# Rebuilding the chunk loop of a gated memory scan inside an eight-stage transformer kernel

## The chip, the cores and the metric

The kernel runs on one core of a Trainium2 chip, in one launch. The metric is the device time in microseconds (us). Names used below: PE is TensorE (matmuls; PEld its weight loads), DVE is VectorE, ACT is ScalarE, POOL is GpSimd, SP the DMA queue.

## What is computed

The input is 2048 tokens by 128 channels, eight sequences of 256. Four layers follow, each an attention part and a feed-forward part with a layer norm ahead and a residual behind. The change touches only the attention part of the last layer, a memory that is trained while it is read, over all 2048 tokens as one sequence in 32 chunks of 64:

```python
for c0 in range(0, S, CHUNK):
    g = _grad_fn(W_state, k[:, sl], v[:, sl]) * GRAD_SCALE   # grad of sum((silu(k W1') W2' - v)**2)
    gn = jnp.maximum(jnp.linalg.norm(g, axis=-1, keepdims=True), EPS)
    g = g * jnp.minimum(MAX_GRAD_NORM / gn, 1.0)
    # per token: Sm = et*Sm - tt*g ; Wm = (1-at)*Wm + Sm
    h = silu(einsum('btd,btod->bto', q[:, sl], W1t)); outs.append(einsum('bto,btpo->btp', h, W2t))
```

All tokens of a chunk take their gradient at the state of the chunk's start, so a chunk is a few small matmuls; the state at its end is needed before the next chunk can begin.

## The kernel before

Eight stages run one after the other, each in blocks with one hand-written instruction list for each engine and counting semaphores between them. Nothing is reordered by a scheduler: what stands behind a waiting instruction on its engine waits too. The stage of the change is `l3_scan` (tiles `l3s_`), between `l3_prepare` (`l3p_`) and `l3_output` (`l3o_`). Its loop runs over the 32 chunks, 32 channels (DM) by 64 tokens (CHUNK).

In chunk c PE makes `z` (layer 1 on the keys), ACT its tanh `e1`, DVE the doubled activation `hd` and its half `h`, PE `pred`, DVE the error `dp` and its square, PE `dh`, DVE `dz` and its square. PE sums squares over channels with a column of ones (L2012, L2015) and transposes `dz`, `dp` and `h` to token-major (`turned`). DVE forms the squared norm `gn` (L2125), takes its inverse root by an integer guess and two Newton-like steps of single columns (L2127 to L2142), copies the transposed tokens to `tok` (L2137) and writes three coefficient tiles, `dweC`, `dweE` and `dc`, which are gradient times root times a per-token factor. PE multiplies them with keys and activations (L2027, L2028); DVE adds the results to `base`, the decayed old states that POOL prepares, and so has the new state (L2160 for the C part of both layers, L2164 its transpose, L2166 for the E part). The reading side follows in the gaps: `y1` of the chunk before (three matmuls, L1983 to L1985), `h2` from it, `h2a` and `h2c` on POOL, `hh`, `m2`, then `y2` of two chunks before (three matmuls, L1992 to L1994), which ACT copies to `retr`. In PE's list `y1` and `y2` stand between `z` and `pred`:

```python
if 0 <= c - 2:
    o = c - 2
    pe.wait_ge(s["h2s_ready"], 2 * (o + 1))
    pe.wait_ge(s["m2_ready"], o + 1)
    nc.tensor.matmul(y2, state[:, o % 3, 1, 0, :], h2a[:, :], start=True, stop=False)
```

## Time and profile before

| what | value |
|---|---|
| median of 3 runs | 3252.93 us (3251.36 to 3253.91) |
| profiled execution, its own time | 3252.68 us |
| span of its instructions | 3250.9 us |
| busy PE, DVE, ACT, POOL in the span | 2952.7, 2280.7, 1423.9, 744.1 us |
| `l3_scan`, first to last instruction | 2794.9 to 3035.2 us |

The busy figures are of all eight stages. For one stage they say little: what counts there is a step that repeats 32 times and which instruction each of its waits ends on. Times below are from the start of the span.

### The profile page before, as it was taken

What the parts mean: (1) busy time and instruction counts of PE and PEld (TensorE: products, weight loads), DVE (VectorE), ACT (ScalarE), POOL (GpSimd) and SP (SyncE); (2) the same over time, 40 slices, a digit from 0 to 9 for tenths busy, and PEclk for the clock granted to TensorE, in tenths of its full rate; (3) what the DMA queues carried; (4) which work ended last, traced back from release to release, by engine and by line L of the source; (5) the groups of instructions that cost most, each with busy time, mean ns of one, the idle gap of its engine ahead of it and who ended that gap; (6) DMA issues with size and microseconds to landing.
All of it is one profiled execution on the core that took longest, in us unless ns stands there. A gap on an engine that the chain in (4) does not pass through costs nothing. (4 is left out here: it accounts for less than half of the span.)

```text
span 3250.9 us, 43246 instructions
## 1 busy us (share of the span) xinstructions
PE 2952.7 (91%) x15848; PEld 1835.6 (56%) x15848; DVE 2280.7 (70%) x4741; ACT 1423.9 (44%) x2563; POOL 744.1 (23%) x608
## 2 busy tenths in 40 slices
PE   5999999999987999999999999999997676766599
PEld 3666666666553555555555555555544343544488
DVE  5788888888426777777777777777745656766554
ACT  2666666666621444444444444444443302100253
POOL 1000000000000444444444444444452000244100
PEclk7999999999976999999999999999999767555599
DMA  4111212210013111011111111111101000000000
GB/s 93 25 40 36 50 26 50 50 26 21 2 44 80 27 39 35 18 40 40 39 40 40 40 39 27 40 29 24 39 1 35 0 7 3 1 1 1 17 1 14
DMA packets 40338, 95.83 MB, mean 29 GB/s; under 512 B 12296, under 2 KB 29374, under 8 KB 30398
## 3 DMA queue, kind: packets, MB, share of 16 engines
q1 hardware_dynamic: 40126, 93.06, 12.7%
q8 instruction: 126, 2.06, 0.3%
q14 instruction: 86, 0.70, 0.1%
HBM read 35.10 MB, written 7.34 MB: 13 GB/s over the span
## 5 line engine op out<-in xcount | busy, mean ns | idle before, releaser
L916 ACT ACTIVATE l1a_PT<-l1a_st 128x512 f32<-128x512 f32 x1024 | 596.5, 598 | 759.7 <-PE l1a_st L832 755.8
L933 DVE TENSOR_REDUCE l1a_m<-l1a_aux 128x1 f32<-128x512 f32 x1024 | 667.0, 684 | 125.3 <-PE l1a_aux L794 123.2
L441 DVE TENSOR_REDUCE l0s_mquad<-l0s_mx 128x1 f32<-128x512 f32 x1024 | 635.0, 682 | 170.1 <-PE l0s_mx L309 170.1
L883 POOL TENSOR_TENSOR l1a_acc<-l1a_acc,l1a_PT 128x1024 f32<-128x1024 f32 x224 | 569.6, 2543 | 680.6 <-ACT l1a_PT L916 680.6
L417 ACT ACTIVATE l0s_PT<-l0s_st 128x512 f32<-128x512 f32 x1024 | 528.6, 602 | 237.0 <-PE l0s_st L325 234.4
L845 PE MATMUL l1a_ov<-l1a_PT,l1a_V 128*64 128x512 f32 x2048 | 495.7, 605 | 0.0
L830 PE MATMUL l1a_st<-l1a_QA,l1a_KA 128*128 128x512 f32 x1024 | 447.0, 437 | 2.3 <-issue 2.3
L325 PE MATMUL l0s_st<-l_QS,l_KS 128*128 128x512 f32 x1024 | 438.2, 431 | 3.7 <-ACT l0s_PT L417 3.6
L309 PE MATMUL l0s_mx<-l_KS,l_QS 120*128 120x512 f32 x1024 | 415.6, 413 | 20.3 <-DMA l_KS<-qk_rows 20.3
L832 PE MATMUL l1a_st<-l1a_QB,l1a_KB 65*128 65x512 f32 x1024 | 405.3, 396 | 0.0
L794 PE MATMUL l1a_aux<-l1a_KA,l1a_QA 128*128 128x512 f32 x1024 | 398.5, 437 | 0.8 <-DVE l1a_lo L945 0.8
L309 PEld LDWEIGHTS l0s_mx<-l_KS,l_QS 120*128 120x128 f32 x1024 | 328.5, 321 | 64.1 <-DMA l_KS<-qk_rows 21.6
L981 DVE TENSOR_TENSOR l1a_acc<-l1a_acc,l1a_PT 128x1024 f32<-128x1024 f32 x224 | 272.5, 1216 | 90.9 <-ACT l1a_PT L916 90.9
L794 PEld LDWEIGHTS l1a_aux<-l1a_KA,l1a_QA 128*128 128x128 f32 x1024 | 200.7, 196 | 176.8 <-DVE l1a_m L933 82.0
L339 PE MATMUL l0s_ov<-l0s_PT,l_V 128*32 128x256 f32 x4096 | 274.1, 385 | 0.0
L325 PEld LDWEIGHTS l0s_st<-l_QS,l_KS 128*128 128x128 f32 x1024 | 195.3, 191 | 115.0 <-ACT l0s_PT L417 86.9
L845 PEld LDWEIGHTS l1a_ov<-l1a_PT,l1a_V 128*64 128x64 f32 x2048 | 124.3, 136 | 239.1 <-issue 177.3
L830 PEld LDWEIGHTS l1a_st<-l1a_QA,l1a_KA 128*128 128x128 f32 x1024 | 193.7, 189 | 109.3 <-issue 61.2
L872 POOL MEMSET l1a_KB<- 1x4096 f32 x1 | 3.5, 3504 | 949.0 <-POOLq L148 949.0
L832 PEld LDWEIGHTS l1a_st<-l1a_QB,l1a_KB 65*128 65x128 f32 x1024 | 193.6, 189 | 47.4 <-issue 13.5
L339 PEld LDWEIGHTS l0s_ov<-l0s_PT,l_V 128*32 128x32 f32 x4096 | 106.8, 109 | 103.8 <-issue 50.0
L968 DVE SCALAR_TENSOR_TENSOR top_X<-l1a_aux,l1a_rinv,top_X 128x128 f32<-128x128 f32 x256 | 71.8, 344 | 54.7 <-PE l1a_aux L817 54.7
(349 smaller groups left out, 2852.7 us busy)
## 6 DMA issues: line engine op xcount, KB each, us to landing
l1a_KA<-l1a_hi SPq DMA_DIRECT2D x32, 512.0 KB, 8.0
l_QS<-qk_rows SPq DMA_DIRECT2D x64, 192.0 KB
l_KS<-qk_rows SPq DMA_DIRECT2D x64, 192.0 KB
l1a_QA<-l1a_hi SPq DMA_DIRECT2D x16, 512.0 KB, 4.5
l1a_QA<-l1a_lo SPq DMA_DIRECT2D x16, 512.0 KB, 8.7
l1a_QB<-l1a_hi SPq DMA_DIRECT2D x16, 512.0 KB, 4.6
l1a_KB<-l1a_lo SPq DMA_DIRECT2D x16, 512.0 KB, 6.5
qk_rows<-l0s_hi SPq DMA_DIRECT2D x64, 64.0 KB, 6.9
```

The lines of the kernel that those rows point to most:

```text
L309: last = nc.tensor.matmul(o, q[:, tile, :], KS[r, h % BUF0, c * CW:(c + 1) * CW], start=True, stop=True)
L325: nc.tensor.matmul(st[:, b % ST0, :], KS[:, h % BUF0, kt * P:(kt + 1) * P], QS[:, h % BUF0, q:q + CW], start=True, stop=True).then_inc(st_ ...
L339: last = nc.tensor.matmul(ov[32 * q:32 * (q + 1), u % 2, :], V[:, u // 2, 2 * n + e, :], PT[:, (2 * r + e) % PT0, q // 2, at], start=(n == ...
L417: nc.scalar.activation(PT[:, g % PT0, b % 2, :], st[:, b % ST0, :], ACT.Exp).then_inc(exp_done, 1)
L441: nc.vector.tensor_reduce(mquad[:, u % 2, tile, g:g + 1], mx[:, n % MX0, :], axis=AX.X, op=ALU.max).then_inc(mx_free[n % MX0], 1)
L794: last = nc.tensor.matmul(o, QA[:, h % 3, q * P:(q + 1) * P], KA[:, h % 3, c * CW:(c + 1) * CW], start=True, stop=True)
L830: nc.tensor.matmul(st[:, u % ST1, :], KA[:, h % 3, kt * P:(kt + 1) * P], QA[:, h % 3, qc * CW:(qc + 1) * CW], start=True, stop=False)
L832: last = nc.tensor.matmul(st[:, u % ST1, :], KB[:, h % 2, kt * P:(kt + 1) * P], QB[:, h % 2, qc * CW:(qc + 1) * CW], start=False, stop=True)
L845: last = nc.tensor.matmul(ov[HD1 * (qc % 2):HD1 * (qc % 2) + HD1, qc // 2, :], V[:, h // 2 % 2, kt, HD1 * (h % 2):HD1 * (h % 2) + HD1], PT ...
L883: nc.gpsimd.tensor_tensor(acc[:, h % 2, 1, :], first, PT[:, g % PT_SLOTS, :], ALU.add).then_inc(added_pool, 1)
L916: nc.scalar.activation(PT[:, g % PT_SLOTS, (u % 2) * CW:(u % 2 + 1) * CW], st[:, u % ST1, :], ACT.Exp, scale=1.0 / float(np.sqrt(HD1))).th ...
L933: nc.vector.tensor_reduce(m4[:, b, q, c:c + 1], src, axis=AX.X, op=ALU.max).then_inc(aux_read, 1)
```

## The change

Nothing outside `l3_scan` changes, except that `state` has four buffers instead of three. Inside it:

- One coefficient tile `dwe` per chunk replaces `dweC`, `dweE` and `dc`. It is the smaller of root and a bound, times the gradient, read straight from PSUM. The per-token factors sit elsewhere: in `ktokC` and `ktokE` (keys scaled once before the loop), in the copies of `hd` that ACT writes to `tok` with a scale (`half`), in `ckq` (scaled by POOL in each chunk) and in `m2` (by `thM`).
- `h` is gone. `hd` has three buffers; its transpose `htok` is read by ACT, which also forms its squared norm `hn` with an accumulating Square. The squaring on POOL is gone.
- The inverse root is an integer guess and two quadratics `qa`, `qb` of the same `t`, then two products.
- The states of the layers are written apart: layer 1's C part first, right behind its own matmul `first_c` (`z` waits for it alone), layer 2's C part after `h2` and `m2`, the E parts of both in the next chunk between the two squarings, W2's transpose after `hd`.
- `y2` and `hh` run one chunk later and stand behind the transposes on PE; POOL does `base` and `ckq` ahead of `h2a` and `h2c`.

```diff
 NORM_SCALE = (2.0 * GRAD_SCALE) ** 2
-RSQRT_BITS, RSQRT_A, RSQRT_B = float(0x5F1FFFF9), 2.38924456 * 0.703952253, 0.703952253
+RSQRT_BITS, RSQRT_LEAD = float(0x5F375A00), 0.2740573528119397
+RSQRT_A = (-4.242039363890335, 5.2654562046628435)
+RSQRT_B = (-0.9034941036821542, 1.706815688486069)
+COEF_UNIT = RSQRT_LEAD / NORM_SCALE ** 0.5
...
@@ -1706,7 +1709,7 @@
...
-        T["state"] = sb("state", [DM, 3, 2, 2, DM])
+        T["state"] = sb("state", [DM, 4, 2, 2, DM])
...
@@ -1916,41 +1919,50 @@
...
+    hd = sb("hd", [DM, 3, CHUNK])
...
+    sq = sb("sq", [DM, 2, CHUNK])
+    tok = sb("tok", [CHUNK, 2, DM])
...
+    half = sb("half", [CHUNK, 2, NCH])
...
+    ktokC = sb("ktokC", [CHUNK, NCH, DM])
+    ktokE = sb("ktokE", [CHUNK, NCH, DM])
+    ckq = sb("ckq", [CHUNK, 2, CHUNK])
+    dwe = sb("dwe", [CHUNK, 4, 2, DM])
...
+    zp, dhb, turned, norms, upd_a, upd_b, y1b, hyb = [ps(f"bank{i}", [P, CW]) for i in range(8)]
+    z, pred, pn = zp[0:DM, 0:CHUNK], zp[0:DM, CHUNK:2 * CHUNK], zp[0:CHUNK, 2 * CHUNK:2 * CHUNK + 1]
...
+    tz, tp = turned[0:CHUNK, 0:DM], turned[0:CHUNK, DM:2 * DM]
...
+    first_c, second_c = upd_a[0:DM, 0:DM], upd_b[0:DM, 0:DM]
+    both_e = upd_b[0:DM, DM:3 * DM]
...
@@ -1966,206 +1978,224 @@
...
+        pe.wait_ge(s["second_coef"], o + 1)
+        pe.wait_ge(s["ckq_done"], o + 1)
...
+        nc.tensor.matmul(y1, state[:, o % 4, 0, 0, :], T["qA"][:, at(o)], start=True, stop=False)
+        nc.tensor.matmul(y1, state[:, o % 4, 0, 1, :], T["qC"][:, at(o)], start=False, stop=False)
+        nc.tensor.matmul(y1, dwe[:, o % 4, 0, :], ckq[:, o % 2, :], start=False, stop=True
                          ).then_inc(s["y1_full"], 1)
...
+        pe.wait_ge(s["hd_ready"], c + 1)
...
+        nc.tensor.matmul(pred, state[:, c % 4, 1, 0, :], hd[:, c % 3, :], start=True, stop=True
+                         ).then_inc(s["pred_full"], 1)
...
+        nc.tensor.transpose(htok, hd[:, c % 3, :], ident[0:DM, 0:DM]).then_inc(s["htok_full"], 1)
...
+        nc.tensor.matmul(dh, W2[:, c % 2, :], dp[:, :], start=True, stop=True).then_inc(s["dh_full"], 1)
...
+            pe.wait_ge(s["second_coef"], c)
+        nc.tensor.transpose(tp, dp[:, :], ident[0:DM, 0:DM])
...
+        nc.tensor.matmul(pn, sq[:, 1, :], ones[0:DM, 0:1], start=True, stop=True).then_inc(s["pn_full"], 1)
...
+        nc.tensor.matmul(zn, sq[:, 0, :], ones[0:DM, 0:1], start=True, stop=True).then_inc(s["zn_full"], 1)
+        nc.tensor.transpose(tz, dz[:, :], ident[0:DM, 0:DM]).then_inc(s["turned_full"], 1)
...
+        pe.wait_ge(s["tok_done"], 3 * min(c + 1, NCH))
...
+            pe.wait_ge(s["m2_ready"], o)
+        nc.tensor.matmul(hh, hd[:, o % 3, :], h2[:, :], start=True, stop=True).then_inc(s["hh_full"], 1)
...
         pe.wait_ge(s["h2s_ready"], 2 * (o + 1))
         pe.wait_ge(s["m2_ready"], o + 1)
...
+        nc.tensor.matmul(y2, state[:, o % 4, 1, 0, :], h2a[:, :], start=True, stop=False)
+        nc.tensor.matmul(y2, state[:, o % 4, 1, 1, :], h2c[:, :], start=False, stop=False)
+        nc.tensor.matmul(y2, dwe[:, o % 4, 1, :], m2[:, :], start=False, stop=True).then_inc(s["y2_full"], 1)
...
+        pe.wait_ge(s["first_coef"], c + 1)
+        nc.tensor.matmul(first_c, ktokC[:, c, :], dwe[:, c % 4, 0, :], start=True, stop=True
+                         ).then_inc(s["first_full"], 1)
+        pe.wait_ge(s["tok_done"], 3 * (c + 1))
+        pe.wait_ge(s["second_coef"], c + 1)
...
+            pe.wait_ge(s["ends_done"], c)
+        nc.tensor.matmul(second_c, tok[:, 0, :], dwe[:, c % 4, 1, :], start=True, stop=True)
+        nc.tensor.matmul(both_e[:, 0:DM], ktokE[:, c, :], dwe[:, c % 4, 0, :], start=True, stop=True)
+        nc.tensor.matmul(both_e[:, DM:2 * DM], tok[:, 1, :], dwe[:, c % 4, 1, :], start=True, stop=True
+                         ).then_inc(s["upd_full"], 1)
         @block.scalar
...
         nc.scalar.activation(e1[:, :], z, ACT.Tanh, scale=0.5).then_inc(s["e1_done"], 1)
...
+        act.wait_ge(s["htok_full"], c + 1)
+        nc.scalar.activation(hsq[:, :], htok, ACT.Square, scale=0.5, accum_out=hn[:, :]).then_inc(s["tok_done"], 1)
...
+        for i in range(2):
+            nc.scalar.activation(tok[:, i, :], htok, ACT.Copy, scale=half[:, i, c:c + 1]).then_inc(s["tok_done"], 1)
...
         @block.gpsimd
...
+        pool.wait_ge(s["hd_ready"], c + 1)
+        link(nc.gpsimd.tensor_tensor(rest[:, :], rest[:, :], hd[:, c % 3, :], ALU.mult))
+        nc.gpsimd.tensor_tensor(slope[:, :], rest[:, :], sig[:, :], ALU.add).then_inc(s["slope_done"], 1)
...
+            pool.wait_ge(s["ends_done"], c)
...
+        link.open(nc.gpsimd.tensor_scalar(base[:, 0, :, :], now[:, :, 1, :], T["C0"][:, end(c)], 1.0,
+                                          ALU.mult, ALU.mult))
+        link(nc.gpsimd.tensor_scalar(base[:, 1, :, :], now[:, :, 0, :], T["A"][:, end(c)], 1.0,
+                                     ALU.mult, ALU.mult))
+        nc.gpsimd.tensor_tensor(base[:, 1, :, :], base[:, 1, :, :], base[:, 0, :, :], ALU.add
+                                ).then_inc(s["base_c"], 1)
+        nc.gpsimd.tensor_scalar(base[:, 2, :, :], now[:, :, 1, :], T["E0"][:, end(c)], 1.0,
+                                ALU.mult, ALU.mult).then_inc(s["base_e"], 1)
...
+        nc.gpsimd.tensor_scalar(ckq[:, c % 2, :], T["CKQ"][:, at(c)], thU[:, c:c + 1], 1.0,
+                                ALU.mult, ALU.mult).then_inc(s["ckq_done"], 1)
...
         nc.gpsimd.tensor_tensor(h2a[:, :], h2[:, :], T["A"][:, at(o)], ALU.mult).then_inc(s["h2s_ready"], 1)
         nc.gpsimd.tensor_tensor(h2c[:, :], h2[:, :], T["C0"][:, at(o)], ALU.mult).then_inc(s["h2s_ready"], 1)
...
         @block.vector
...
+by_end = [T[n][0:CHUNK, :].rearrange("p (c t) -> p c t", t=CHUNK)[:, :, CHUNK - 1] for n in ("C", "E")]
...
+link.open(nc.vector.scalar_tensor_tensor(thC[:, :], T["theta"][:, :], COEF_UNIT, by_end[0],
+                                         op0=ALU.mult, op1=ALU.mult))
...
+link.open(nc.vector.tensor_scalar(half[:, 0, :], thC[:, :], 0.5, None, ALU.mult))
...
+for kt, th in ((ktokC, thC), (ktokE, thE)):
+    link.open(nc.vector.tensor_tensor(kt[:, :, :], T["ktok"][:, :, :],
+                                      th[:, :].unsqueeze(2).broadcast_to([CHUNK, NCH, DM]), ALU.mult))
+dve.wait_ge(s["dve_order"], link.count)
...
+        nc.vector.scalar_tensor_tensor(hd[:, c % 3, :], e1[:, :], 1.0, z, op0=ALU.add, op1=ALU.mult
+                                       ).then_inc(s["hd_ready"], 1)
...
+            nc.vector.transpose(W2[:, c % 2, :], state[:, c % 4, 1, 0, :]).then_inc(s["w2_done"], 1)
...
+        nc.vector.tensor_tensor(sq[:, 1, :], dp[:, :], dp[:, :], ALU.mult).then_inc(s["dp_squared"], 1)
...
+            nc.vector.tensor_tensor(state[:, c % 4, :, 1, :], base[:, 2, :, :],
+                                    both_e.rearrange("p (l d) -> p l d", l=2), ALU.add).then_inc(s["ends_done"], 1)
...
+        nc.vector.tensor_tensor(dz[:, :], dh, slope[:, :], ALU.mult).then_inc(s["dz_ready"], 1)
...
+        nc.vector.tensor_tensor(sq[:, 0, :], dz[:, :], dz[:, :], ALU.mult).then_inc(s["dz_squared"], 1)
+        dve.wait_ge(s["pn_full"], c + 1)
+        dve.wait_ge(s["tok_done"], 3 * c + 1)
+        link(nc.vector.tensor_scalar(side[:, :], pn, hn[:, :], EPS3 ** 2 / NORM_SCALE, ALU.mult, ALU.max))
+        dve.wait_ge(s["zn_full"], c + 1)
+        link(nc.vector.scalar_tensor_tensor(gn[:, :], zn, T["k2"][:, c:c + 1], side[:, :],
+                                            op0=ALU.mult, op1=ALU.add))
...
+        link(nc.vector.scalar_tensor_tensor(t, r0, gn[:, :], r0, op0=ALU.mult, op1=ALU.mult))
+        link.open(nc.vector.scalar_tensor_tensor(qa, t, RSQRT_A[0], t, op0=ALU.add, op1=ALU.mult))
...
+        link.open(nc.vector.scalar_tensor_tensor(qb, t, RSQRT_B[0], t, op0=ALU.add, op1=ALU.mult))
...
+        link(nc.vector.scalar_tensor_tensor(rough, qa, RSQRT_A[1], r0, op0=ALU.add, op1=ALU.mult))
+        link(nc.vector.scalar_tensor_tensor(root, qb, RSQRT_B[1], rough, op0=ALU.add, op1=ALU.mult))
+        dve.wait_ge(s["turned_full"], c + 1)
+        for i, (grad, done) in enumerate(((tz, "first_coef"), (tp, "second_coef"))):
+            nc.vector.scalar_tensor_tensor(dwe[:, c % 4, i, :], root.broadcast_to([CHUNK, DM]), 1.0 / COEF_UNIT,
+                                           grad, op0=ALU.min, op1=ALU.mult).then_inc(s[done], 1)
...
+        dve.wait_ge(s["first_full"], c + 1)
...
+        nc.vector.tensor_tensor(state[:, new, 0, 0, :], base[:, 1, 0, :], first_c, ALU.add
+                                ).then_inc(s["first_done"], 1)
...
+            dve.wait_ge(s["h2s_ready"], 2 * o)
...
+        nc.vector.scalar_tensor_tensor(m2[:, :], hh, thM[:, o:o + 1], T["C"][0:CHUNK, at(o)],
+                                       op0=ALU.mult, op1=ALU.mult).then_inc(s["m2_ready"], 1)
...
+        dve.wait_ge(s["upd_full"], c + 1)
+        nc.vector.tensor_tensor(state[:, (c + 1) % 4, 1, 0, :], base[:, 1, 1, :], second_c, ALU.add
+                                ).then_inc(s["second_done"], 1)
```

PE's list around the two reads, in a chunk of the steady part, before (L1983 to L1985 are `y1`, L1992 to L1994 `y2`, L1997 `pred`, L2002 `dh`):

```order
L1973 MATMUL l3s_bank<-l3a_k,l3a_state 32x64
L1983 MATMUL l3s_bank<-l3a_qA,l3a_state 32x64
L1984 MATMUL l3s_bank<-l3a_qC,l3a_state 32x64
L1985 MATMUL l3s_bank<-l3a_CKQ,l3s_dc 32x64
L1992 MATMUL l3s_bank<-l3s_h2a,l3a_state 32x64
L1993 MATMUL l3s_bank<-l3s_h2c,l3a_state 32x64
L1994 MATMUL l3s_bank<-l3s_m,l3s_dc 32x64
L1997 MATMUL l3s_bank<-l3s_hd,l3a_state 32x64
L2002 MATMUL l3s_bank<-l3s_dp,l3a_W 32x64
```

and in the changed kernel (L1994 to L1996 `y1`, L2002 `pred`, L2008 `htok`, L2014 `dh`, L2021 `zn`, L2022 `tz`, L2029 `hh`):

```order
L1985 MATMUL l3s_bank<-l3a_k,l3a_state 32x64
L1994 MATMUL l3s_bank<-l3a_qA,l3a_state 32x64
L1995 MATMUL l3s_bank<-l3a_qC,l3a_state 32x64
L1996 MATMUL l3s_bank<-l3s_ckq,l3s_dwe 32x64
L2002 MATMUL l3s_bank<-l3s_hd,l3a_state 32x64
L2008 MATMUL l3s_bank<-top_ident,l3s_hd 64x32
L2014 MATMUL l3s_bank<-l3s_dp,l3a_W 32x64
L2017 MATMUL l3s_bank<-top_ident,l3s_dp 64x32
L2019 MATMUL l3s_bank<-top_ones,l3s_sq 64x1
L2021 MATMUL l3s_bank<-top_ones,l3s_sq 64x1
L2022 MATMUL l3s_bank<-top_ident,l3s_dz 64x32
L2029 MATMUL l3s_bank<-l3s_h,l3s_hd 64x64
```

The three matmuls of `y2` have left the place between `y1` and `pred`; they now follow `hh` behind `tz`.

DVE's list from the squared norm to the first coefficients, before:

```order
L2125 SCALAR_TENSOR_TENSOR l3s_gn<-l3s_bank,l3a_k,l3s_side 64x1
L2127 TENSOR_SCALAR l3s_r<-l3s_gn 64x1
L2129 TENSOR_SCALAR l3s_gn<-l3s_gn 64x1
L2130 TENSOR_SCALAR l3s_gn<-l3s_gn 64x1
L2132 SCALAR_TENSOR_TENSOR l3s_r<-l3s_r,l3s_gn 64x1
L2133 SCALAR_TENSOR_TENSOR l3s_r<-l3s_r 64x1
L2137 COPY l3s_tok<-l3s_bank 64x96
L2139 SCALAR_TENSOR_TENSOR l3s_r<-l3s_r,l3s_gn 64x1
L2140 SCALAR_TENSOR_TENSOR l3s_r<-l3s_r 64x1
L2141 SCALAR_TENSOR_TENSOR l3s_r<-l3s_r 64x1
L2142 TENSOR_SCALAR l3s_r<-l3s_r 64x1
L2143 TENSOR_SCALAR l3s_dweC<-l3s_tok,l3s_r,l3s_thC 64x64
```

and in the changed kernel, up to layer 1's state (L2178):

```order
L2160 SCALAR_TENSOR_TENSOR l3s_gn<-l3s_bank,l3a_k,l3s_side 64x1
L2163 TENSOR_SCALAR l3s_r<-l3s_gn 64x1
L2164 SCALAR_TENSOR_TENSOR l3s_r<-l3s_r,l3s_gn 64x1
L2165 SCALAR_TENSOR_TENSOR l3s_r<-l3s_r 64x1
L2167 SCALAR_TENSOR_TENSOR l3s_r<-l3s_r 64x1
L2169 SCALAR_TENSOR_TENSOR l3s_r<-l3s_r 64x1
L2170 SCALAR_TENSOR_TENSOR l3s_r<-l3s_r 64x1
L2173 SCALAR_TENSOR_TENSOR l3s_dwe<-l3s_r,l3s_bank 64x32 x2
L2178 TENSOR_TENSOR l3a_state<-l3s_base,l3s_bank 32x32
L2186 SCALAR_TENSOR_TENSOR l3s_h<-l3s_e,l3s_bank 32x64
```

Eleven instructions from L2125 up to the one that writes `dweC` have become seven up to `dwe`; the copy of `tok` is off DVE, and one state addition follows.

POOL's list from the end of `slope` on, before:

```order
L2061 TENSOR_TENSOR l3s_sq<-l3s_h 32x64
L2067 TENSOR_TENSOR l3s_h2a<-l3s_h,l3a_A 32x64
L2068 TENSOR_TENSOR l3s_h2c<-l3s_h,l3a_C 32x64
L2074 TENSOR_SCALAR l3s_base<-l3a_state,l3a_C 32x64
L2075 TENSOR_SCALAR l3s_base<-l3a_state,l3a_A 32x64
L2076 TENSOR_SCALAR l3s_base<-l3a_state,l3a_E 32x64
L2078 TENSOR_TENSOR l3s_base<-l3s_base 32x64
```

and in the changed kernel (L2103 is `ckq`):

```order
L2088 TENSOR_TENSOR l3s_slope<-l3s_rest,l3s_sig 32x64
L2093 TENSOR_SCALAR l3s_base<-l3a_state,l3a_C 32x64
L2095 TENSOR_SCALAR l3s_base<-l3a_state,l3a_A 32x64
L2097 TENSOR_TENSOR l3s_base<-l3s_base 32x64
L2099 TENSOR_SCALAR l3s_base<-l3a_state,l3a_E 32x64
L2103 TENSOR_SCALAR l3s_ckq<-l3a_CKQ,l3s_thU 64x64
L2110 TENSOR_TENSOR l3s_h2a<-l3s_h,l3a_A 32x64
L2111 TENSOR_TENSOR l3s_h2c<-l3s_h,l3a_C 32x64
```

The two products `h2a` and `h2c` moved from ahead of the bases to behind them and `ckq`, which is new; the square of `h` (L2061) is gone.

## Rows read from the trace of the kernel before

**Rows 1.** Busy us of each engine, then PEclk, in two stretches.
```profile
...
2750.00:2790.00 40.00, 40.00 (x225) 31.32 (x223) 32.41 (x19) 6.38 (x6) 0.00 (x0) 0.50 0.00 1
2800.00:3020.00 220.00, 152.90 (x1099) 105.11 (x1099) 145.09 (x802) 18.93 (x89) 103.47 (x327) 0.50 0.00 1
...
```

**Rows 2.** Waits in 2800:3020: us in total, times, longest.
```profile
...
PE l3s_bank L2027 <- DVE l3s_dweC L2143: 56.4, 30, 2.4
...
```

**Rows 3.** One tile, all its instructions: duration min/median/max, first and last start.
```profile
...
L2101 DVE SCALAR_TENSOR_TENSOR l3s_dp<-l3s_bank,l3a_v x32: 211/213/213, 2797.2 to 3026.1; 32x64 f32<-32x64 f32 x32
L2104 DVE TENSOR_TENSOR l3s_sq<-l3s_dp x32: 211/214/265, 2797.4 to 3026.4; 32x64 f32<-32x64 f32 x32
...
```

**Rows 4.** Timeline of one chunk, from its first matmul: start, duration.
```profile
...
2905.23 0.42 PE L1973 MATMUL l3s_bank<-l3a_k,l3a_state 32*32 32x64 f32 x2
...
2905.44 0.41 PE L1983 MATMUL l3s_bank<-l3a_qA,l3a_state 32*32 32x64 f32 x2
...
2905.92 0.21 DVE L2092 SCALAR_TENSOR_TENSOR l3s_hd<-l3s_e,l3s_bank 32x64 f32<-32x64 f32 x1 [0.42 <-ACT l3s_e L2038]
...
2906.35 0.41 PE L1992 MATMUL l3s_bank<-l3s_h2a,l3a_state 32*32 32x64 f32 x2
...
2907.25 0.41 PE L1997 MATMUL l3s_bank<-l3s_hd,l3a_state 32*32 32x64 f32 x2
...
2907.71 0.21 DVE L2101 SCALAR_TENSOR_TENSOR l3s_dp<-l3s_bank,l3a_v 32x64 f32<-32x64 f32 x1 [1.36 <-PE l3s_bank L1997]
...
```

**Rows 5.** Timeline of the chunk before it, up to its last update.
```profile
...
2901.27 0.37 DVE L2117 TENSOR_TENSOR l3s_sq<-l3s_dz 32x64 f32<-32x64 f32 x1
...
2901.70 0.37 PE L2015 MATMUL l3s_bank<-top_ones,l3s_sq 32*64 32x1 f32 x2
...
2902.20 0.21 DVE L2125 SCALAR_TENSOR_TENSOR l3s_gn<-l3s_bank,l3a_k,l3s_side 64x1 f32<-64x1 f32 x1
2902.45 0.14 DVE L2127 TENSOR_SCALAR l3s_r<-l3s_gn 64x1 int32<-64x1 int32 x1
...
2902.75 0.21 DVE L2132 SCALAR_TENSOR_TENSOR l3s_r<-l3s_r,l3s_gn 64x1 f32<-64x1 f32 x1
...
2903.96 0.14 DVE L2142 TENSOR_SCALAR l3s_r<-l3s_r 64x1 f32<-64x1 f32 x1
2904.14 0.30 DVE L2143 TENSOR_SCALAR l3s_dweC<-l3s_tok,l3s_r,l3s_thC 64x64 f32<-64x64 f32 x1
...
2904.50 0.31 PE L2027 MATMUL l3s_bank<-l3s_dweC,l3a_ktok 64*32 64x32 f32 x2 [1.85 <-DVE l3s_dweC L2143]
...
2904.96 0.21 DVE L2160 TENSOR_TENSOR l3a_state<-l3s_base,l3s_bank 32x64 f32<-32x64 f32 x1
...
```

**Rows 6.** Timeline of the first chunk.
```profile
...
2794.86 1.28 ACT L2038 ACT_TABLE_LOAD   x1 [3.32 <-PEq L1764]
...
2798.18 0.27 DVE L2117 TENSOR_TENSOR l3s_sq<-l3s_dz 32x64 f32<-32x64 f32 x1
...
```

**Rows 7.** Timeline, GpSimd alone, in the chunk of group 5.
```profile
...
2901.25 0.31 POOL L2068 TENSOR_TENSOR l3s_h2c<-l3s_h,l3a_C 32x64 f32<-32x64 f32 x1
...
2901.56 0.43 POOL L2074 TENSOR_SCALAR l3s_base<-l3a_state,l3a_C 32x64 f32<-32x64 f32 x1
...
2902.09 0.43 POOL L2075 TENSOR_SCALAR l3s_base<-l3a_state,l3a_A 32x64 f32<-32x64 f32 x1
...
2902.61 0.43 POOL L2076 TENSOR_SCALAR l3s_base<-l3a_state,l3a_E 32x64 f32<-32x64 f32 x1
...
2903.01 0.32 POOL L2078 TENSOR_TENSOR l3s_base<-l3s_base 32x64 f32<-32x64 f32 x1
...
```

**Rows 8.** Timeline of VectorE in the preparation.
```profile
...
2787.63 1.21 DVE L1901 TENSOR_TENSOR l3p_d<-l3a_ktok 64x1024 f32<-64x1024 f32 x1
...
```

**Rows 9.** Timeline of the scan's end.
```profile
...
3034.98 0.21 ACT L2044 ACTIVATE l3a_retr<-l3s_bank 32x64 f32<-32x64 f32 x1 [1.98 <-PE l3s_bank L1994]
...
```

**Rows 10.** One line in 2642:2650, where PEclk passes from half to full.
```profile
...
L1330 PE MATMUL l2f_po<-l2f_ew,top_xnT x8: 592/1061/1222, 2642.4 to 2647.9; 128*128 128x512 f32 x8
...
```

255 lines of the change are left out of this document (93 added, 162 removed).

## The prediction

> **What bounds the kernel now.** I read the timeline of the scan first, then the waits, then the windows. The tile `dp` is written once a chunk, 32 times, first at 2797.2 and last at 3026.1 [rows 3]: 31 steps in 228.9 us. The first step has no `y2`, which is worth 0.90 (below), so a steady step is (228.9 + 0.9) / 31 = 7.41 us. It runs from `sq` at 2901.27 through the state at 2904.96 [rows 5], `z` at 2905.23 and `pred` at 2907.25 to `dp` at 2907.71 [rows 4], and from there over `dh` and `dz` to the next `sq`. The reader is to see one ring: `z`, tanh, `hd`, `pred`, `dp`, `dh`, `dz`, its square, norm, root, coefficients, update, `z`. No engine is full: of 220 us PE is busy 152.9 and DVE 145.1 [rows 1]. PE's longest wait is for DVE's coefficient tile, 56.4 us in 30 chunks [rows 2]. One stretch of the ring is no data dependence: `hd` starts at 2905.92 and is 0.21 long, but `pred`, which reads it, starts at 2907.25, because `y1` (from 2905.44) and `y2` (from 2906.35) stand ahead of it on PE [rows 4]. So each us taken off the ring is worth 31, as long as nothing off the ring becomes late.
>
> **The change part by part**, us per chunk. "z+" counts from the start of `z`, 2905.23.
>
> A. `y2` leaves the place ahead of `pred`: it held PE from 2906.35 to 2907.25 [rows 4], so -0.90. `pred` then starts at z+1.12; `hd` ends at z+0.90, so `y1` is the cover still on the path. `y2` and `hh` go behind `tz`, under the root. From the starts of before the order `zn`, `tz`, `hh`, `y2`, `first_c` needs about 1.6 behind `zn`, and the coefficients come 1.86 behind it (0.41 + 1.22 + 0.23, below). They stay hidden with 0.26 to spare; beyond that each 0.1 late costs 3.1 us.
>
> B. `dp` comes 0.90 earlier, and its square can meet POOL's `slope`, a two-input product. That a DVE product of two SBUF tiles slows beside one on POOL is in the rows: the square of `dz` took 0.37, started at 2901.27 while `h2c` ran from 2901.25 to 2901.56 [rows 5, 7], the square of `dp`, same shape, 0.21 [rows 3]. POOL's `slope` should end near z+2.0, the square start at z+1.82. Between 0 and +0.14; I take +0.07.
>
> C. The square of `dz` no longer meets `h2c` but the first base product. In the first chunk, beside just that, it took 0.27 [rows 6], against 0.37 in the steady part: -0.10, bounds 0 and -0.16.
>
> D. `gn` waits now for the copy of two columns and `side`: it starts 0.50 behind `zn` (2901.70 to 2902.20), while `zn` itself takes 0.37 and a reader follows 0.04 later [rows 5]. The copy goes and the norm of `dp` is taken before `dz`: 0.41, so -0.09 (0 if `side` stays late).
>
> E. The root: from `gn` to the first coefficients 1.94 (2902.20 to 2904.14). A dependent step costs 0.25 behind a 0.21 operation (`gn` to the guess) and 0.18 behind a 0.14 one (2903.96 to 2904.14) [rows 5]. New: `gn` 0.25, guess 0.18, `t` 0.25, `qa` 0.18 (`qb` rides behind it), `rough` 0.18, `root` 0.18: 1.22, so -0.72, bounds -0.65 and -0.75.
>
> F. `dweC` starts 0.36 ahead of its matmul (2904.14 to 2904.50) [rows 5]. `dwe` of one layer has half the elements and reads PSUM; nearest are a column at 0.14 and 32x64 at 0.21, so 0.18 and 0.05 to reach PE: -0.13, bounds -0.10 and -0.16.
>
> G. The update: from its first matmul to `z` 0.73 (2904.50 to 2905.23) [rows 4, 5]. One matmul stands ahead of the first state instead of two, but three follow that PE must finish before `z`: -0.09, bounds 0 and -0.12.
>
> At nothing: ACT's Square and two scaled copies (busy 18.9 of 220 us [rows 1], done before `hh`); the E states, which take the slot of `h2` between the squarings; `h2`, `m2` and layer 2's state, which DVE does between `z` and tanh. If that cover were gone, each is 0.2.
>
> Sum: -0.90 + 0.07 - 0.10 - 0.09 - 0.72 - 0.13 - 0.09 = -1.96. A step becomes 5.45; bounds 5.23 (all low ends) and 5.90 (all high ends). 31 steps: 169.0 instead of 228.9, so -59.9.
>
> Once per run: DVE scales the keys for all chunks before the first tanh may start: two products of 64x1024 at 1.21 [rows 8] and seven short ones, about 3.6; the activation table's load of 1.28 [rows 6], which the tanh waited for until now, hides 1.2 of it: +2.4. At the end `dp` to the last `retr` was 3034.98 + 0.21 - 3026.1 = 9.1 [rows 3, 9]; now three rounds drain instead of two, and `h2a` waits for the `y2` before it: I count 9.8, +0.7.
>
> Total: -59.9 + 2.4 + 0.7 = -56.8. Against the profiled run's own 3252.68 (span 3250.9; the median, 3252.93, is the same) that is 3195.9 us. The bounds of a step give 3189 to 3210.
>
> [...] For the product of B the row shows 0.37 against 0.21. [...]
>
> **Rivals.**
> 1. *POOL becomes the ring.* `h2` now waits for `h2c` of the same round, `h2c` stands behind three bases and `ckq`, these wait for the E states, and `y1` waits for `h2`. From the E states on: base 0.40, base 0.52, sum 0.31, base 0.40, `ckq` 0.40, `h2a` and `h2c` 0.31 each, by the spacings and durations of [rows 7]: 2.65. `h2` to `y1` 0.25, `y1` to `pred` 0.91, to `dp` 0.46 [rows 4], its square and the E states 0.65, two hand-overs 0.14: 2.41. The ring is 5.06, 0.39 below the forecast. For it: three of these have a second operand now, and `ckq` has 64 partitions. If each of the four took 0.60 instead of 0.43, the ring is 5.74: +9, 3205.
> [...]
> [...]
> 4. *Slower.* The one mechanism: POOL's scaled products with a second operation. They lie four times in ring 1, so that ring is 5.06 + 4x with x us more for each. The time of before is reached at a step of (228.9 - 3.1) / 31 = 7.28, so x = 0.56, products of 0.99. At 1.2 each: a step of 8.14, +27, 3280. The row has 0.43 for the one-operation form [rows 7]; nothing shows more.
> 5. *It does nothing*: a wait that I overlooked keeps the step at 7.3, 3250. PE's list speaks against it: `y2` is no longer ahead of `pred`.
>
> **How the numbers follow.** Forecast (3189 to 3210, likeliest 3195.9) 0.66; rival 1 beyond that 0.11, rival 2 0.06, rival 3 0.10, rival 5 0.02, rival 4 0.03, gains smaller still for causes unseen 0.02. The range reaches from 3185 to 3215: the forecast's bounds, a piece of rival 1 above and of a partly risen clock below; it leaves out rivals 2 to 5. Faster by over 0.2% (6.5 us, about what a measurement can tell here) 0.95, within 0.2% 0.02, slower 0.03.
>
> **What would show it.** Starts of `dp` 5.45 apart; `pred` right behind the third matmul of `y1`, 1.1 behind `z`; `gn` to first coefficients 1.2; `y2` under the root, with PE idle behind it until the coefficients; PEclk 0.50. [...]

## The result, and the profile after

The changed kernel takes 3203.57 us (median of 4 runs, 3197.06 to 3204.99) against 3252.74 of the kernel before (3251.36 to 3253.91, 4 runs): a ratio of 0.9845, 95% interval 0.9828 to 0.9862, 49 us less. The forecast was 3195.9 us in a range from 3185 to 3215, so the range holds the time, and the gain came out 8 us smaller than forecast.

All profiles are compared by one number that does not depend on what the stages outside the scan took: the distance from one `dp` to the next. Here is the tile `dp` after, as in [rows 3]: duration minimum, median and maximum, first and last start.

```profile
...
L2141 DVE SCALAR_TENSOR_TENSOR l3s_dp<-l3s_bank,l3a_v x32: 211/212/213, 2799.6 to 2974.9; 32x64 f32<-32x64 f32 x32
...
```

From 2799.6 to 2974.9 are 175.3 us, 5.655 a step instead of 7.385. The time goes as follows.

| part | before | after | difference | forecast |
|---|---|---|---|---|
| 31 steps | 228.9 | 175.3 | -53.6 | -59.9 |
| first `z` to first `dp` | 2.3 | 4.2 | +1.9 | +2.4 |
| first `z` against the span's start | 2794.9 | 2795.4 | +0.5 | 0 |
| last `dp` to the end of the last `retr` | 9.1 | 11.4 | +2.3 | +0.7 |
| behind the scan | 215.7 | 216.9 | +1.2 | 0 |
| span | 3250.9 | 3203.2 | -47.7 | -56.8 |

Two of the four terms outside the steps are the change's own. The 0.5 ahead of the scan and the 1.2 behind it are not: the same code there moved by several us from run to run (the first `dp` stands between 2793.4 and 2800.4 in the profiles of this case).

The scan's window, to be read beside [rows 1]: busy us of PE, PEld, DVE, ACT and POOL, then PEclk.

```profile
...
2800.00:2970.00 170.00, 153.92 (x1033) 99.72 (x1033) 105.71 (x630) 37.88 (x210) 95.49 (x330) 0.50 0.01 1
...
```

PE is now busy 154 of 170 us, with nearly the same matmuls in three quarters of the time, and PEclk is the same 0.50. So rival 3, a higher clock of PE, is out. The waits: first one line of the kernel before, in 2800:3020, the weight loads' wait for the coefficients (the matmuls' own is in [rows 2]), then four of the changed kernel in 2800:2970.

```profile
...
PEld l3s_bank L2027 <- DVE l3s_dweC L2143: 61.9, 30, 2.5
...
```

```profile
...
DVE l3s_dp L2141 <- PE l3s_bank L2002: 25.0, 30, 0.9
...
POOL l3s_h2a L2110 <- PE l3s_bank L2038: 24.7, 27, 1.0
...
PEld l3s_bank L2041 <- DVE l3s_dwe L2173: 13.2, 30, 1.5
...
DVE l3s_h L2186 <- POOL l3s_h2c L2111: 7.1, 27, 0.3
...
```

The weight loads' wait for coefficients fell from 61.9 to 13.2 us. Two lines are new: GpSimd's `h2a` waits 24.7 us for L2038, the last of the three `y2` matmuls, and VectorE's `h2` waits for `h2c`. Now the timeline of one step, from `z` to the next `pred`; it answers to [rows 4, 5].

```profile
...
2904.75 0.42 PE L1985 MATMUL l3s_bank<-l3a_k,l3a_state 32*32 32x64 f32 x2
...
2905.45 0.21 DVE L2135 SCALAR_TENSOR_TENSOR l3s_hd<-l3s_e,l3s_bank 32x64 f32<-32x64 f32 x1
...
2906.24 0.41 PE L2002 MATMUL l3s_bank<-l3s_hd,l3a_state 32*32 32x64 f32 x2
...
2906.69 0.21 DVE L2141 SCALAR_TENSOR_TENSOR l3s_dp<-l3s_bank,l3a_v 32x64 f32<-32x64 f32 x1 [0.91 <-PE l3s_bank L2002]
...
2907.66 0.21 DVE L2155 TENSOR_TENSOR l3s_sq<-l3s_dz 32x64 f32<-32x64 f32 x1
...
2907.93 0.36 PE L2021 MATMUL l3s_bank<-top_ones,l3s_sq 32*64 32x1 f32 x2
...
2908.41 0.21 DVE L2160 SCALAR_TENSOR_TENSOR l3s_gn<-l3s_bank,l3a_k,l3s_side 64x1 f32<-64x1 f32 x1 [0.30 <-PE l3s_bank L2021]
...
2909.37 0.42 PE L2038 MATMUL l3s_bank<-l3s_m,l3s_dwe 64*32 64x64 f32 x2
...
2909.64 0.28 DVE L2173 SCALAR_TENSOR_TENSOR l3s_dwe<-l3s_r,l3s_bank 64x32 f32<-64x32 f32 x2
...
2909.87 0.31 PE L2041 MATMUL l3s_bank<-l3s_dwe,l3s_ktokC 64*32 64x32 f32 x2
2909.94 0.31 POOL L2110 TENSOR_TENSOR l3s_h2a<-l3s_h,l3a_A 32x64 f32<-32x64 f32 x1 [0.91 <-PE l3s_bank L2038]
...
2910.22 0.31 POOL L2111 TENSOR_TENSOR l3s_h2c<-l3s_h,l3a_C 32x64 f32<-32x64 f32 x1
...
2910.45 0.42 PE L1985 MATMUL l3s_bank<-l3a_k,l3a_state 32*32 32x64 f32 x2
2910.66 0.21 DVE L2186 SCALAR_TENSOR_TENSOR l3s_h<-l3s_e,l3s_bank 32x64 f32<-32x64 f32 x1 [0.26 <-POOL l3s_h2c L2111]
...
2911.01 0.39 PE L1994 MATMUL l3s_bank<-l3a_qA,l3a_state 32*32 32x64 f32 x2
...
2911.89 0.41 PE L2002 MATMUL l3s_bank<-l3s_hd,l3a_state 32*32 32x64 f32 x2
...
```

The reader is to see two paths from `gn` at 2908.41 on. The one that the forecast followed: coefficients at 2909.64, `first_c` at 2909.87, `z` at 2910.45. Behind it `pred` could start at z+1.12, as in the run with two buffers below, where `y1` starts straight behind `z`. The other: last `y2` matmul at 2909.37, `h2a` at 2909.94, `h2c` at 2910.22, `h2` at 2910.66 (0.26 idle, released by `h2c`), `y1` at 2911.01, and behind its three matmuls `pred` at 2911.89. That is z+1.44, not z+1.12. `hd` of this kernel starts 0.70 behind `z` and takes 0.21, so it is there before. The second path closes on itself: from the last `y2` to `pred` 2.52, from `pred` (2906.24) over `dp`, the squares, `tz` and `hh` to the next last `y2` (2909.37) 3.13, together 5.65. It is a ring of exactly one step, and the root is not in it. The same trace shows the step without it: in the second to fourth chunks, before `h2a` has a `y2` to wait for, `pred` starts at z+1.12, and the second step takes 5.34; from the fourth step on `pred` stands at z+1.44 and nearly every step takes 5.65 or 5.66.

The ends of the scan. First chunk, beside [rows 6]: the table load of 1.28 is over at 2797.13, and the tanh starts at 2798.65, when the two key products (1.21 each) are done.

```profile
...
2795.85 1.28 ACT L2060 ACT_TABLE_LOAD   x1 [3.83 <-PE l3s_bank L1985]
...
2797.23 1.21 DVE L2126 TENSOR_TENSOR l3s_ktokE<-l3a_ktok,l3s_thE 64x1024 f32<-64x1024 f32 x1
...
2798.65 0.21 ACT L2060 ACTIVATE l3s_e<-l3s_bank 32x64 f32<-32x64 f32 x1 [1.52 <-DVE l3s_gn L2129]
...
```

Last rounds, beside [rows 9]: when no new chunk is left and only the reading side runs, between one `y2` and the next lie `h2a`, `h2c` and, in the first, `h2`, each waiting for the one ahead.

```profile
...
2981.08 0.42 PE L2038 MATMUL l3s_bank<-l3s_m,l3s_dwe 64*32 64x64 f32 x2
...
2982.36 0.21 DVE L2186 SCALAR_TENSOR_TENSOR l3s_h<-l3s_e,l3s_bank 32x64 f32<-32x64 f32 x1 [2.97 <-POOL l3s_h2c L2111]
...
2983.84 0.42 PE L2038 MATMUL l3s_bank<-l3s_m,l3s_dwe 64*32 64x64 f32 x2
...
2984.41 0.31 POOL L2110 TENSOR_TENSOR l3s_h2a<-l3s_h,l3a_A 32x64 f32<-32x64 f32 x1 [2.18 <-PE l3s_bank L2038]
...
2986.06 0.21 ACT L2073 ACTIVATE l3a_retr<-l3s_bank 32x64 f32<-32x64 f32 x1 [1.55 <-PE l3s_bank L2038]
...
```

### The profile page after: what moved, and what is told of

Same layout as the page of the kernel before. It is cut to its first block and busy times, and to the rows that moved or that the text cites. A ratio compares the mean times of both kernels' runs of the same rounds, so it can differ in the third digit from the quotient of the medians.

```text
span 3203.2 us, 43118 instructions
## 1 busy us (share of the span) xinstructions
PE 2956.0 (92%) x15784; PEld 1831.3 (57%) x15784; DVE 2241.2 (70%) x4554; ACT 1444.0 (45%) x2691; POOL 734.6 (23%) x608
## 5 line engine op out<-in xcount | busy, mean ns | idle before, releaser
L183 PE MATMUL n_tp<-top_ident,n_xn 128*128 128x128 f32 x128 | 34.5, 464 | 83.4 <-DVE n_xn L168 83.4
```

## The experiments

Twelve kernels, each a small edit of one of the two. "Step" is last `dp` less first `dp`, by 31; "median" is the median of the 31 steps; "root" is from the start of `gn` to that of the first coefficients and "pred" its start behind `z`, both as medians of the chunks. Ratios are to the kernel before on the same chip, with 95% interval. Where the intervals of two kernels overlap, the step in the trace tells them apart, not the time; each kernel has one trace.

| kernel | time, us | ratio | step | median | pred | root |
|---|---|---|---|---|---|---|
| before | 3252.7 | 1 | 7.385 | 7.40 | 2.02 | 1.94 |
| after | 3203.6 | 0.9845 (0.9828 to 0.9862) | 5.655 | 5.66 | 1.44 | 1.23 |
| two buffers | 3197.8 | 0.9831 (0.9817 to 0.9844) | 5.548 | 5.53 | 1.12 | 1.42 |
| one operation | 3207.2 | 0.9861 (0.9845 to 0.9876) | 5.658 | 5.66 | 1.44 | 1.23 |
| `y2` ahead again | 3225.6 | 0.9915 (0.9900 to 0.9930) | 6.387 | 6.43 | 2.03 | 1.42 |
| root alone, in before | 3247.8 | 0.9980 (0.9971 to 0.9990) | 7.165 | 7.19 | 2.03 | 1.73 |
| `y2` late alone, in before | 3248.6 | 0.9988 (0.9979 to 0.9998) | 7.232 | 7.26 | 1.12 | 2.00 |
| `y2` late and POOL reordered, in before | 3230.4 | 0.9930 (0.9914 to 0.9947) | 6.558 | 6.55 | 1.12 | 1.99 |
| two spare two-input products | 3202.9 | 0.9844 (0.9828 to 0.9861) | 5.658 | 5.65 | 1.25 | 1.41 |
| two spare scaled products | 3204.4 | 0.9852 (0.9836 to 0.9869) | 5.658 | 5.66 | 1.41 | 1.26 |
| two buffers, pair first | 3192.7 | 0.9820 (0.9807 to 0.9834) | 5.368 | 5.33 | 1.12 | 1.23 |
| the same, constants later | 3192.9 | 0.9817 (0.9804 to 0.9831) | 5.377 | 5.33 | 1.12 | 1.23 |
| pair first, spare products | 3199.9 | 0.9838 (0.9822 to 0.9854) | 5.552 | 5.52 | 1.12 | 1.41 |
| old root, in after | 3211.8 | 0.9880 (0.9863 to 0.9898) | 5.919 | 5.88 | 1.12 | 1.77 |

**Two buffers for h2a and h2c.** The edit takes away what `h2a` waits for:

```
-    h2a = sb("h2a", [DM, CHUNK])
+    h2a = sb("h2a", [DM, 2, CHUNK])        (h2c, and all that read them, alike)
...
-                    if o >= 1:
-                        pool.wait_ge(s["y2_full"], o)
+                    if o >= 2:
+                        pool.wait_ge(s["y2_full"], o - 1)
```

> The changed kernel with two buffers for h2a and h2c, so that POOL writes them without waiting for the y2 of the chunk before. Theory P (PE's order): in the changed kernel y1, and behind it pred, is late because h2 waits for h2c, h2c for h2a, and h2a for the end of y2, which stands behind hh; POOL itself sits idle 0.9 us ahead of h2a. Then h2 follows the first state addition at once, pred starts 1.1 behind z instead of 1.45, and a step falls from 5.66 to 5.3: about -11 us, 3192. Theory Q (POOL is short of time, as rival 1 of the prediction priced it: three bases and ckq): POOL finishes h2c at the same time as now, the step stays at 5.66, no change.

`pred` went to z+1.12 as expected, but the step fell by 0.107 us only, not by 0.36: theory P was right on the wait and missed what follows. VectorE and GpSimd in its root, from the timeline:

```profile
...
2905.66 0.21 DVE L2160 SCALAR_TENSOR_TENSOR l3s_gn<-l3s_bank,l3a_k,l3s_side 64x1 f32<-64x1 f32 x1 [0.30 <-PE l3s_bank L2021]
...
2906.25 0.31 POOL L2110 TENSOR_TENSOR l3s_h2a<-l3s_h,l3a_A 32x64 f32<-32x64 f32 x1
...
2906.33 0.25 DVE L2165 SCALAR_TENSOR_TENSOR l3s_r<-l3s_r 64x1 f32<-64x1 f32 x1
2906.51 0.14 DVE L2167 SCALAR_TENSOR_TENSOR l3s_r<-l3s_r 64x1 f32<-64x1 f32 x1
2906.53 0.31 POOL L2111 TENSOR_TENSOR l3s_h2c<-l3s_h,l3a_C 32x64 f32<-32x64 f32 x1
2906.61 0.24 DVE L2169 SCALAR_TENSOR_TENSOR l3s_r<-l3s_r 64x1 f32<-64x1 f32 x1
...
2907.08 0.28 DVE L2173 SCALAR_TENSOR_TENSOR l3s_dwe<-l3s_r,l3s_bank 64x32 f32<-64x32 f32 x2
...
```

`h2a` and `h2c` no longer wait, so they run at 2906.25 and 2906.53, under the root. `qa` (L2165) takes 0.25 and `rough` (L2169) 0.24 instead of 0.15, and the coefficients come 1.42 behind `gn`. The ends tell more than the durations: `qa` ends at 2906.58, 0.02 behind `h2a`, and `rough` at 2906.85, 0.01 behind `h2c`. `qb` (L2167), of the same form as `qa`, was issued 0.02 ahead of `h2c` and took its plain 0.14. So both operations that started 0.07 to 0.09 into such a product, and with their plain 0.15 would have ended inside it, lasted until it was over, in 29 of 32 chunks. In medians the balance is -0.32 for `pred` and +0.19 for the root, and the step went from 5.66 to 5.53.

**One operation in the scaled products**, to tell the ring through `y2` from a ring through GpSimd's own work:

```
-   ..., T["C0"][:, end(c)], 1.0, ALU.mult, ALU.mult)
+   ..., T["C0"][:, end(c)], None, ALU.mult)          (A, E0 and thU alike)
```

> The changed kernel with POOL's four scaled products (three bases, ckq) in the form with one operation, which took 0.43 in the kernel before, where the form with two took 0.31 in the changed one. It puts some 0.45 us more work on POOL in each chunk, ahead of h2a. Theory P: POOL has 0.9 idle ahead of h2a, so nothing moves, 0 +- 2 us, and that idle time falls to about 0.45. Theory Q: each 0.45 goes onto the step, +14 us. A third possibility: the duration does not depend on the form but on something else in the changed kernel; then the products stay at 0.31 and the run tells nothing of P and Q.

```profile
...
2907.10 0.43 POOL L2093 TENSOR_SCALAR l3s_base<-l3a_state,l3a_C 32x64 f32<-32x64 f32 x1 [0.65 <-DVE l3a_state L2145]
...
2909.66 0.31 POOL L2106 TENSOR_TENSOR l3s_h2a<-l3s_h,l3a_A 32x64 f32<-32x64 f32 x1 [0.47 <-PE l3s_bank L2038]
...
```

The products grew from 0.31 to 0.43 us, GpSimd's idle time ahead of `h2a` shrank from 0.91 to 0.47, and the step stayed, 5.658. So GpSimd's load does not set `h2a`'s start; the end of `y2` does.

**y2 ahead of pred again**, in the changed kernel (its copy to `retr` on ScalarE moved with it):

```
+ y2 x3  ahead of  pe.wait_ge(s["hd_ready"], c + 1); pred
- y2 x3  behind hh
```

> The changed kernel with y2 put back on PE between y1 and pred (retr is copied ahead of the scaled copies of hd on ACT). By term A of the prediction, y2 there costs 0.90 on pred, so pred starts 2.02 behind z. By theory P the wait of h2 for h2c goes away at the same time (y2 is done long before), which gives back 0.35: step 5.66 + 0.55 = 6.2, +17 us. If term A had been worth its full 0.90 in the changed kernel, the step would be 6.55, +28 us.

The step is 6.387 on average, between the 6.2 and the 6.55 that were expected: neither had the longer root. Beside the fastest kernel (two buffers, pair first, below), `pred` stands at z+2.03 instead of 1.12 and the root takes 1.42 instead of 1.23, since the pair now runs under it: 0.91 + 0.19 = 1.10, and the median steps are 6.43 and 5.33.

**The new root alone**, in the kernel before:

```
-   r1 = r0 * (-B gn) * r0;  r2 = (r1 + A) * r0;  three operations of a second step;  scale and min
+   t = r0 * gn * r0;  qa = (t + A0) * t;  qb = (t + B0) * t;  rough = (qa + A1) * r0;  root = (qb + B1) * rough;  scale and min
```

> The kernel before with nothing changed but the inverse root: integer guess, two quadratics, two products, and the scale with its bound as a last step; the copy of tok stays on VectorE between them. By the steps of term E, gn to dweC becomes 0.25 + 0.18 + 0.25 + 0.18 + 0.18 + 0.17 (copy) + 0.18 + 0.18 = 1.57 instead of 1.94: a step of 7.04, -11.5 us against the kernel before (3241). The rest of term E (0.35) then belongs to the moved copy and the dropped scale. Rival: the root is hidden behind the turned transposes or the update, then nothing.

```profile
...
2902.96 0.31 POOL L2080 TENSOR_TENSOR l3s_base<-l3s_base 32x64 f32<-32x64 f32 x1
2902.97 0.31 DVE L2136 SCALAR_TENSOR_TENSOR l3s_r<-l3s_r 64x1 f32<-64x1 f32 x1
...
```

The step fell by 0.22, not by the 0.35 expected (7.04), and the time by 7 us, not 11.5. `rough` (L2136) took 0.31: it started 0.01 behind GpSimd's sum of two base products and ended 0.01 behind its end, in 29 of 32 chunks. So 0.16 of the 0.37 was lost to that: the same collision as above, in the other kernel.

**y2 late alone**, in the kernel before: the three `y2` matmuls behind the turn of `dz`, and nothing else.

```
- y2 x3  behind y1, ahead of  pred
+ y2 x3  ahead of  hh
```

> The kernel before with one edit: TensorE issues the three y2 matmuls behind the turn of dz and ahead of hh, instead of ahead of y1 and pred; POOL's order is left alone. Theory P (the one-buffer pair h2a/h2c and POOL's order decide): pred comes 0.90 us earlier after z, but POOL now stands at h2a waiting for the end of the late y2, with the base products of the next state queued behind it, so the state add waits for them: the step (7.385 us between dp of one chunk and the next) falls by some 0.2 us only, to about 7.2, and the time by about 6 us, to 3248. Theory Q (the order on TensorE alone is worth its 0.90 us, as term A of the prediction had it): step 6.5 us, time 3227 us.

```profile
...
2907.00 0.31 POOL L2067 TENSOR_TENSOR l3s_h2a<-l3s_h,l3a_A 32x64 f32<-32x64 f32 x1 [2.21 <-PE l3s_bank L2017]
...
2907.58 0.44 POOL L2074 TENSOR_SCALAR l3s_base<-l3a_state,l3a_C 32x64 f32<-32x64 f32 x1
...
2909.54 0.21 DVE L2160 TENSOR_TENSOR l3a_state<-l3s_base,l3s_bank 32x64 f32<-32x64 f32 x1 [0.64 <-POOL l3s_base L2078]
...
```

Step 7.232. `pred` did come 0.90 sooner, at z+1.12. But `h2a` stood 2.21 us for the end of `y2` (L2017), the base products were queued behind it, and the state's addition (L2160) then stood 0.64 us for their sum. The order on TensorE by itself is worth 0.15 us a step.

**y2 late, and GpSimd's base products ahead of the pair**, in the kernel before:

```
- pool:  sig, rest, slope;  h2a, h2c;  bases
+ pool:  sig, rest, slope;  bases;  h2a, h2c
```

> The kernel before with the y2 matmuls late, as in the run beside this one, and POOL's pair h2a, h2c moved behind its base products. P: pred at 0.90 us sooner after z less what y1 then waits for h2, which waits for h2c: step 6.5 to 6.9 us, time 3226 to 3238 us. Q: the same 6.5 us and 3226 us as TensorE's order alone gives; P is told from Q by the first run, where only this kernel should gain.

6.558 a step, 0.83 below before: the two moves together bring what `y2` alone does not. GpSimd's new order alone was not run. In the kernel before the last base product ends at 2903.33 and the state is added at 2904.96 [rows 5, 7], so earlier bases have nothing to give there; what the pair's new place gives the square of `dz` (0.21 instead of 0.37) is not told apart.

**Two spare products of two SBUF inputs** behind `ckq`, in the changed kernel:

```
+   for i in range(2):
+       nc.gpsimd.tensor_tensor(spare[:, i, :, :], base[:, 0, :, :], base[:, 2, :, :], ALU.mult)
```

> The changed kernel with two more POOL instructions in each step: two products of two SBUF tiles of 32x64 into a spare tile, right behind ckq, where POOL otherwise has 0.91 us of idle time and VectorE goes through the root. They lead to nothing. Theory X (VectorE's instructions with two SBUF inputs run longer beside a POOL product of two SBUF inputs): the root's two quadratics' steps take 0.24 instead of 0.15 us each, gn to the coefficient tile 1.42 instead of 1.23 us, the step 5.85 instead of 5.655 us, the time 6 us above the changed kernel's 3203.6. Theory Y (the longer root in the kernel with two buffers had another cause, such as the order of the waits): nothing changes, 3203.6 us.

```profile
...
2902.45 0.58 POOL L2108 TENSOR_TENSOR l3s_spare<-l3s_base 32x64 f32<-32x64 f32 x2
...
2902.53 0.25 DVE L2169 SCALAR_TENSOR_TENSOR l3s_r<-l3s_r 64x1 f32<-64x1 f32 x1
...
2902.81 0.24 DVE L2173 SCALAR_TENSOR_TENSOR l3s_r<-l3s_r 64x1 f32<-64x1 f32 x1
...
2904.11 0.21 DVE L2190 SCALAR_TENSOR_TENSOR l3s_h<-l3s_e,l3s_bank 32x64 f32<-32x64 f32 x1
...
```

The price came as theory X said: 0.25 and 0.24, root 1.41. The time did not: step 5.658, 3202.9 us. Neither theory had that. VectorE's `h2` tells why: in the changed kernel it waited 0.26 for `h2c`; here it has no wait left, and `pred` is at z+1.25 instead of 1.44. The root's 0.19 was taken out of slack, the time by which `z` came earlier than the ring through `y2` could use.

**Two spare scaled products** at the same place:

```
+       nc.gpsimd.tensor_scalar(spare[:, i, :, :], base[:, 0, :, :], 1.0, 1.0, ALU.mult, ALU.mult)
```

> The changed kernel with two more POOL instructions in each step at the same place as in the run with the two spare products, but each scales one SBUF tile of 32x64 by a constant (one SBUF input, two operations). Theory X1 (it takes two SBUF inputs on POOL to hold VectorE up, as the square of dz beside POOL's scaled product, 0.21 us, says): step 5.655 us and 3203.6 us as the changed kernel. Theory X2 (any POOL instruction on SBUF does it): gn to the coefficient tile 1.42 us, step 5.85 us, 3209.6 us.

The two root operations took 0.17 each instead of 0.15, `gn` to coefficients 1.26. Nearly nothing (0.03), as X1 said; but since this step also has the slack, only the durations bear on it, not the time. They started as far into the scaled product (0.07 to 0.08) as above into the one with two inputs, and ended 0.01 to 0.02 behind it as there. But this product takes 0.23 and the one with two inputs 0.31, so the run does not show whether its kind or its length makes the difference (more under rival 2, below).

**Two buffers, and the pair at the head of GpSimd's round**:

```
  pool, round c:
+   h2a, h2c (of chunk c - 2)
    sig, rest, slope, bases, ckq
-   h2a, h2c (of chunk c - 2)
```

> The changed kernel with two buffers each for h2a and h2c, and with POOL's pair moved from the end of its round to the head, ahead of sig and rest, where VectorE has no instruction with two SBUF inputs. If POOL's pair beside the root cost the kernel with two buffers 0.19 us in a step and 0.03 at the square of dp (its step was 5.548 us): step 5.33 us, gn to the coefficient tile 1.23 us, time 7 us below the 3197.8 of the kernel with two buffers, 3191 us. If the root was longer for another reason: step 5.55 us and 3198 us. If the pair now holds up sig, rest and slope so that dz waits: h2a starts 0.3 us behind z's start and the two take 0.6 us, which ends about when e1 is there; over 0.3 us of delay in slope would show in dz, and would give a step of 5.6 us or more.

```profile
...
2903.36 0.42 PE L1985 MATMUL l3s_bank<-l3a_k,l3a_state 32*32 32x64 f32 x2
...
2903.53 0.31 POOL L2085 TENSOR_TENSOR l3s_h2a<-l3s_h,l3a_A 32x64 f32<-32x64 f32 x1 [1.59 <-DVE l3s_h L2186]
...
2903.81 0.31 POOL L2086 TENSOR_TENSOR l3s_h2c<-l3s_h,l3a_C 32x64 f32<-32x64 f32 x1
...
2904.12 0.23 POOL L2091 TENSOR_SCALAR l3s_sig<-l3s_e 32x64 f32<-32x64 f32 x1
...
2904.53 0.41 PE L2002 MATMUL l3s_bank<-l3s_hd,l3a_state 32*32 32x64 f32 x2
...
```

Step 5.368, 3192.7 us, the fastest kernel of the case with the next. The pair runs beside `z` and tanh, where no VectorE operation is seen slowed by it (`m2` 0.27, the E states 0.17 and `hd` 0.21, as in the changed kernel); `sig` starts 0.06 behind `hd`, as without it; the root is back at 1.23.

**The same, with the key products behind the first hd**:

```
- dve:  ktokC, ktokE;  consts_done;  hd(0)
+ dve:  hd(0);  ktokC, ktokE;  consts_done;  dp(0)
- act, pool:  wait for consts_done first
+ act:  wait for it behind the first Square;  pool:  ahead of the first ckq
```

> The kernel with two buffers and POOL's pair at the head of its round, and in addition the two large products of the token keys (1.21 us each) issued on VectorE behind hd of the first chunk instead of ahead of it, with the waits of ScalarE and POOL on them moved to behind the first square and ahead of the first ckq. The steps are unchanged (5.33 us). The first dp waits behind the products on VectorE's queue all the same, unless the table load of ScalarE hid part: the load ends at z plus 1.8 us, so hd of the first chunk comes 1.5 us earlier and the products then run 2.4 us; dp of the first chunk comes 0.2 us later to 0.7 us earlier than without the edit. Rival: 1.5 us earlier. Either is within what the time can tell, so the place of the first dp in the trace decides.

```profile
...
2794.16 0.39 PE L1985 MATMUL l3s_bank<-l3a_k,l3a_state 32*32 32x64 f32 x2 [3.99 <-PEq L1767]
...
2795.72 2.52 POOL L2091 TENSOR_SCALAR l3s_sig<-l3s_e 32x64 f32<-32x64 f32 x1 [298.66 <-ACT l3s_e L2059]
2795.80 1.21 DVE L2136 TENSOR_TENSOR l3s_ktokC<-l3a_ktok,l3s_thC 64x1024 f32<-64x1024 f32 x1
...
2798.25 0.20 DVE L2144 SCALAR_TENSOR_TENSOR l3s_dp<-l3s_bank,l3a_v 32x64 f32<-32x64 f32 x1
...
```

From the first `z` (2794.16) to the first `dp` (2798.25) 4.09 us against 4.23 without the edit: inside what was expected, and nothing in the time. The products now stand between `hd` and `dp` on VectorE instead of ahead of tanh. GpSimd's `sig` and with it `slope` came late beside them, so the first step took 5.86 instead of 5.64.

**Pair first, and the spare two-input products**, the control for the slack. The edit puts both in:

```
  pool, round c:
+   h2a, h2c (of chunk c - 2, two buffers)
    sig, rest, slope, bases, ckq
+   spare x2
-   h2a, h2c (of chunk c - 2)
```

> The kernel with two buffers and POOL's pair at the head of its round (step 5.368 us), and in addition the two spare products of two SBUF inputs behind ckq. Theory L (in the changed kernel a ring through y2, h2a, h2c, h2 and y1 set the step and left the root some 0.3 us of slack, which is why the same two spare products lengthened the root there by 0.19 us and the step by nothing): here no ring covers the root, so the step grows by 0.19 to 5.56 us, and the time by 6 us over 3192.7, to 3199. Theory M (the longer root costs nothing anywhere, and the kernel with two buffers was slower for another reason): step 5.37 us, 3193 us.

Step 5.552 (+0.184), root 1.41, 3199.9 us against 3192.7. The same two instructions that cost nothing in the changed kernel cost 5.7 us by the steps (7 by the times) where the ring through `y2` is gone.

**The old root in the changed kernel**:

```
-   r0; t; qa; qb; rough; root                                  (six operations behind gn)
+   r0; g2; g1; r1; r2; r3; p0; p1; root = p1 * constant        (nine)
```

> The changed kernel with the root of the kernel before (initial estimate, two correction steps, last scaling: nine instructions) put back in place of the two quadratics. From gn to the coefficient tile it took 1.94 us with a copy of 0.17 us in the middle, which the changed kernel does not have, so 1.77 us against 1.23: 0.54 us more. Theory L (0.3 us of slack behind the ring through y2): the step grows by 0.21 to 0.25 us, to about 5.88 us (to 6.0 where POOL's pair meets the root's last steps), the time to 3210 to 3214 us. Theory M (no slack, as the prediction's sum had it): by 0.54 us, to 6.20 us, the time to 3220 us.

Root 1.77 (`gn` at 2906.16, coefficients at 2907.93), 0.54 longer; step 5.919, +0.264. So only half of the 0.54 reaches the step: a slack of 0.28, and 5.655 - 5.368 = 0.287 is what the kernel without the ring is faster. In medians: the root is 0.54 longer, `pred` falls back from z+1.44 to z+1.12, and the step grows by 0.22. Theory M's 6.20 is out.

## Why the forecast was right in kind and 8 us short

What the forecast said of the mechanism stands in its main part: the ring from `z` to `z` became shorter by the moved `y2`, the shorter root and the shorter hand-overs, at an unchanged clock. But in the steady steps another ring, through `y2`, sets the time, and the forecast's sum did not have it. What rival 1 says of `h2` was seen too: it was released by GpSimd (7.1 us in 27 chunks). Rival 1 put that down to GpSimd's load, which the run with one operation rules out. A higher clock of PE (rival 3), a slower kernel (4) and no gain (5) did not happen; rival 2 is below. The lower end of the range, 3185, has a piece of a partly risen clock in it. No run shows that term: one matmul took 1.222 at a PEclk of 0.50 and 0.592 at 1.00 in an earlier stage [rows 10], but in 2800:2970 PEclk is 0.50 in every one of the fourteen traces, with PE busy from 118 of 170 us (before) to 158 (two buffers, pair first). The sizes, by its steps, all in us per chunk, from medians:

- **A** (`y2` leaves, -0.90) is the term that was mis-sized. `pred` came to z+1.44, not z+1.12, so the measured gain is 0.58 (from 2.02). The forecast asked only whether `y2`'s new place hides it from `first_c`, and it does (`first_c` waits for coefficients, not for `y2`). It did not ask what a late `y2` makes late: `h2a` and `h2c` have one buffer each, so GpSimd's `h2a` waits for its end; `h2`, which both read, has one buffer too, so the next `h2` waits for `h2c`, `y1` for `h2`, and `pred` stands behind `y1`. The forecast used that wait once, in the drain of the last rounds (+0.7), and left it out of the 31 steps. Its rival 1 had this chain from `h2a` to `dp` and let GpSimd's base products start it, at 5.06 us; what starts it is `y2`, and the ring is 5.65. Shown by two buffers (`pred` at z+1.12), by the one-operation products (GpSimd's load changes, the step doesn't), and by the first chunks of the changed kernel. The two runs with `y2` late in the kernel before show its first link, the late `h2a`; in the first of them it reached the step through the base products and not through `pred`.
- **B** (square of `dp` beside `slope`, +0.07): 0, since `pred` was late enough that `slope` had passed; in the two faster kernels the median of that square is 0.24, +0.03.
- **C** (square of `dz`, -0.10): 0.21 instead of 0.37, -0.16, the low bound. The rows differ in the place: the square starts 0.27 into the first base product, which is nearly over (2907.39 + 0.31, the square at 2907.66); in the one-operation kernel it starts at the same 0.27 and takes 0.21 too. In the first chunk it starts 0.06 into a base product of the same form and takes 0.32.
- **D** (`gn`, -0.09): `zn` at 2907.93, `gn` at 2908.41, 0.48, so -0.02. `gn` waits for `zn`, not for `side`; what was mis-sized is a reader's delay behind `zn`.
- **E** (root, -0.72): 1.23 against the 1.22 forecast, -0.71 in duration. In the step it is worth less: with the old root put back, the step grows by 0.26 and not 0.54. The last 0.28 of this path's gain met the ring through `y2`. A's shortfall and this slack are one loss, seen from its two sides, and not to be added.
- **F** (coefficients to PE, -0.13): 0.36 became 0.23, as forecast.
- **G** (update, -0.09, bounds 0 and -0.12): `first_c` to `z` 0.58 instead of 0.73, -0.15.

The measured terms sum to -0.58 - 0.16 - 0.02 - 0.71 - 0.13 - 0.15 = -1.75, and the median steps differ by 1.74. A came out 0.32 short and D 0.07, while B, C and G together came out 0.19 better than forecast, G beyond its own bound. That these made up for more than half of A's miss is luck. Outside the steps the start is +1.9 and not +2.4: the first tanh comes 3.27 behind `z` (2795.38 to 2798.65), the products and the seven short ones took 3.2 and not 3.6. The end is +2.3 and not +0.7: in the drain a round pays `y2`, `h2a`, `h2c`, `h2` and `y2` in a row, 2.76 from 2981.08 to 2983.84, and the last another 1.8.

**Rival 2**, that the root's single-column steps last longer beside GpSimd's work, was given 0.06 and is half true. It does not act in the changed kernel, by timing alone: the one POOL product of two inputs that would meet the root waits until the root is over. As soon as two-input products stand there, the root is longer by 0.18 or 0.19 us, in four kernels. In the kernel before, `r` at 2902.75 took its plain 0.21 beside a POOL product [rows 5, 7]. That says little: it started 0.14 into a scaled product, that is one with a single SBUF tile of full width. In another chunk of the same trace `r` (at 2806.23) started 0.04 into such a product and took 0.28. The first chunk of the changed kernel shows the same for the square of `dz`, beside a scaled product:

```profile
...
2800.68 0.31 POOL L2095 TENSOR_SCALAR l3s_base<-l3a_state,l3a_A 32x64 f32<-32x64 f32 x1
...
2800.74 0.32 DVE L2155 TENSOR_TENSOR l3s_sq<-l3s_dz 32x64 f32<-32x64 f32 x1
...
```

So a product of two full tiles is not needed for it, and how far the product is when VectorE's instruction starts counts as well: 0.28 at 0.04 and 0.21 at 0.14 for `r`, 0.32 at 0.06 and 0.21 at 0.27 for the square. For GpSimd products with two inputs (0.31) the fourteen traces show one picture: the root's columns with two SBUF inputs that would have ended inside one ended no more than 0.02 behind it, and the squares of 32x64 that started in its first half 0.07 to 0.09 behind it. The other way round a delay is seen too: the base product L2095, issued 0.02 behind the square of `dz`, took a median of 0.38 instead of 0.31. For scaled products there is no one picture: in the one-operation kernel `qa` started a median of 0.04 into one of 0.43 to 0.44 and took its plain 0.15, while `r` of the kernel before took 0.28.

**What stays open.** Why the scaled product with two operations is faster on GpSimd than that with one; no run looks into it. In which part of a scaled product a VectorE instruction with two inputs is held, and whether the product's kind or its length counts: the cases above are single places in the traces, and no run moves the start on purpose. For D, a reader of `zn` starts 0.12 behind its end (2908.29 to 2908.41) where the forecast took 0.04; no run looks for the reason.

## What to carry to other kernels

When an instruction is moved later on one engine, list every buffer that it reads and ask who writes it next: a single-buffered input turns the reader's lateness into a ring through other engines, and that ring, not the work that hides the instruction, can set the step, as it did here (5.65 us against 5.37 without it). An edit that brings little by itself (`y2` late alone, 0.15 us) can be worth 0.83 with its partner on another engine, so a move is to be judged with what waits for it. And when a wait is taken away, look at what the freed instruction now runs beside: two buffers brought `pred` forward by 0.32 us and lost 0.19 of it to a collision, until the pair was also given a place of its own.

## What the runs showed of the hardware that was not expected

- GpSimd's product of a 32x64 tile with a column took 0.31 us with a second operation (times 1.0, L2093 and L2099 of the changed kernel) and 0.43 without it (L2074 to L2076 of the kernel before, and the run with one operation), and the 64x64 one, `ckq`, 0.31 (changed kernel) against 0.44 (one operation). In these products the more complex form was the faster one. The time is real: with four such products in the slower form, the idle time ahead of `h2a` shrank by 0.44.
- VectorE's instructions with two SBUF inputs that started in the first half of a GpSimd product of two inputs (0.31) lasted until that product was over, squares of 32x64 some 0.08 longer, so what they cost depended on when they started. A column of plain 0.15 took 0.31 when it started 0.01 to 0.02 into the product (`rough` in the kernel before with the new root), 0.24 or 0.25 at 0.07 to 0.09 (`qa` and `rough` with two buffers), and 0.20 at 0.12 (L2140 in the two kernels with `y2` late). A square of 32x64 of plain 0.21 took 0.37 at 0.02 (kernel before), 0.27 at 0.12 (the square of `dp` in the same two kernels with `y2` late) and 0.24 at 0.15 (with two buffers).
- Beside a scaled product it was not uniform. Columns took 0.17 at 0.08 (spare scaled products, of 0.23 each), and 0.19 at 0.12 and 0.15 at 0.04 (one operation, of 0.44); squares of 32x64 took 0.32 at 0.06 and 0.21 at 0.27 (changed kernel, of 0.31).
- A delay was seen in the other direction as well: GpSimd's `sig`, 0.23 or 0.24 us in the steps of all timelines, is shown with 2.52 us in the first chunk of the kernel with the later constants, where it starts at 2795.72 and VectorE's two products of 64x1024 run from 2795.80 to 2798.14. GpSimd's next instruction starts at 2798.22, so the wait is real. The two products kept their 1.21 and 1.20.
- ScalarE's Square with a sum (L2066 of the changed kernel) took a second instruction, ACTIVATION_READ_ACCUMULATOR, of 0.19 or 0.20 us.
